# GpSimd multiplies two rounds' states by C in one instruction, and makes five inflows of 32

## The edit

GpSimd multiplies the states of two neighbouring rounds by their two C rows in one instruction of 128 x 1600 elements, after the second of the two scans; the states lie in one ring tensor so that two rounds are one operand. The C rows are loaded in pairs, into three slots of two rows. In a group of 32 rounds GpSimd makes the inflows of rounds 5, 11, 19, 25 and 31, where it made those of rounds 7, 15, 23 and 31; VectorE makes eleven instead of twelve. The B rows have two slots. To find room, the first weights share one tensor with the last C pair and the tokens of y. The very last product stays on VectorE.

```diff
--- before.py
+++ after.py
@@ -58,8 +58,9 @@
 RING = 10
 SEG = DIRS * Q * (CT // CP)
 STEPS = SEG * N
-C_SLOTS, B_SLOTS = 4, 1
-POOL_EVERY, POOL_AT = 8, 7
+PAIR = 2
+C_PAIRS, B_SLOTS = 3, 2
+POOL_AT = (5, 11, 19, 25, 31)
 SUM_LAG, GATE_AT, SKIP_AT = 5, 5, 12
 TURNED_AT, TURN_EVERY = 0, 2
 TURN_DTU_AT, COPY_DTU_AT = (12, 15), (13, 17)
@@ -131,7 +132,7 @@
 
 
 def on_pool(i):
-    return i % POOL_EVERY == POOL_AT
+    return i % N in POOL_AT
 
 
 def turned_in(i):
@@ -248,10 +249,12 @@
 
         mixing = ExitStack()
         row_sel = sb("row_sel", [96, N], BF16, scope=mixing)
-        wx_sb = [sb(f"wx{d}", [P, CT, R + 2 * N], scope=mixing) for d in range(DIRS)]
-        wdt_or_y = sb("wdt_or_y", [P, DIRS * DI], scope=mixing)
-        wdt_sb = [wdt_or_y[2 * N:2 * N + R, d * DI:(d + 1) * DI] for d in range(DIRS)]
-        y_tok = wdt_or_y[0:L, 0:BQ * CP * P]
+        wx_size, y_size = CT * (R + 2 * N), BQ * CP * P
+        first_w = sb("first_w", [P, PAIR * TQ + y_size], scope=mixing)
+        wx_sb = [first_w[:, d * wx_size:(d + 1) * wx_size].rearrange("p (c e) -> p c e", c=CT) for d in range(DIRS)]
+        wdt_sb = [first_w[2 * N:2 * N + R, DIRS * wx_size + d * DI:DIRS * wx_size + (d + 1) * DI] for d in range(DIRS)]
+        last_c_pair = first_w[:, 0:PAIR * TQ].rearrange("p (n t) -> p n t", n=PAIR)
+        y_tok = first_w[0:L, PAIR * TQ:PAIR * TQ + y_size]
         diag_d = [sb(f"diag_d{d}", [P, CT, P], scope=mixing) for d in range(DIRS)]
         vec_sb = [sb(f"vec{d}", [P, CT, VEC], scope=mixing) for d in range(DIRS)]
         neg_a = [sb(f"neg_a{d}", [P, CT * N], scope=mixing) for d in range(DIRS)]
@@ -278,8 +281,9 @@
         xn_flat = xn_tok[:].rearrange("p b d -> p (b d)")
         x_rows = xn_flat[0:2 * N + R, 0:T]
         b_rows, rank_sb = x_rows[0:N], x_rows[2 * N:]
-        states = [sb(f"states{r}", [P, W], scope=mixer) for r in range(RING)]
-        c_row = [sb(f"c_row{r}", [P, TQ], scope=mixer) for r in range(C_SLOTS)]
+        states_ring = sb("states", [P, RING, CP, TQ], scope=mixer)
+        states = [states_ring[:, r, :, :].rearrange("p c t -> p (c t)") for r in range(RING)]
+        c_pair = [sb(f"c_pair{r}", [P, PAIR, TQ], scope=mixer)[:] for r in range(C_PAIRS - 1)] + [last_c_pair]
         b_row = [sb(f"b_row{r}", [P, TQ], scope=mixer) for r in range(B_SLOTS)]
         sb_decay = [sb(f"sb_decay{r}", [P, W], scope=mixer) for r in range(SB_DECAYS)]
 
@@ -473,7 +477,7 @@
         parts_ready = sem("parts_ready")
         b_bank_ready = sem("b_bank_ready")
         rows_stored = sem("rows_stored")
-        c_row_in = [sem(f"c_row_in{r}") for r in range(C_SLOTS)]
+        c_pair_in = [sem(f"c_pair_in{r}") for r in range(C_PAIRS)]
         b_row_in = [sem(f"b_row_in{r}") for r in range(B_SLOTS)]
         pool_inflow_ready = sem("pool_inflow_ready")
         decay_ready = sem("decay_ready")
@@ -603,7 +607,7 @@
                 sp.dma_start(win_sb[d][:], winT[d].rearrange("(k p) e -> p k e", p=P)).then_inc(win_in[d], 16)
                 sp.dma_start(vec_sb[d][:], vec[d]).then_inc(vec_in, 16)
             for d in range(DIRS):
-                sp.dma_start(wx_sb[d][:], wxT[d].rearrange("(c p) e -> p c e", p=P)).then_inc(mixw_in, 16)
+                sp.dma_start(wx_sb[d], wxT[d].rearrange("(c p) e -> p c e", p=P)).then_inc(mixw_in, 16)
                 sp.dma_start(wdt_sb[d], wdtT[d]).then_inc(mixw_in, 16)
                 sp.dma_start(wout_sb[d][:], woutT[d].rearrange("(c p) e -> p c e", p=P)).then_inc(mixw_in, 16)
             sp.dma_start(wfuse_sb[:], wfuseT.rearrange("(k p) e -> p k e", p=P)).then_inc(mixw_in, 16)
@@ -619,8 +623,17 @@
                 sp.dma_start(to[:], rows_dram[d][which, n:n + 1, chunk(q)].rearrange("o t -> (o t)")
                              .partition_broadcast(P)).then_inc(signal, 16)
 
+            def load_c_pair(m):
+                d, q, _, n = place(PAIR * m)
+                r = m % C_PAIRS
+                if m >= C_PAIRS:
+
+                    sp.wait_ge(product_ready, m - C_PAIRS + 1)
+                sp.dma_start(c_pair[r], rows_dram[d][1, n:n + PAIR, chunk(q)].partition_broadcast(P)
+                             ).then_inc(c_pair_in[r], 16)
+
             def load_b_row(i):
-                slot = i // POOL_EVERY % B_SLOTS
+                slot = (POOL_STEPS[i] - 1) % B_SLOTS
                 load_row(b_row[slot], b_row_in[slot], 0, i)
 
 
@@ -628,18 +641,17 @@
             job_result(sp, JOBS[LAST_OF_MIXER][0])
             sp.wait_ge(rows_stored, 16 * DIRS)
             sp.wait_ge(soft_ready, DIRS * CT)
-            load_b_row(POOL_AT)
+            pool_rounds = [i for i in range(STEPS) if on_pool(i)]
+            for i in pool_rounds[:B_SLOTS]:
+                load_b_row(i)
             for i in range(STEPS):
-                if i >= C_SLOTS:
-
-                    sp.wait_ge(product_ready, i - C_SLOTS + 1)
-                load_row(c_row[i % C_SLOTS], c_row_in[i % C_SLOTS], 1, i)
-                ahead = i + POOL_EVERY
-                if on_pool(ahead) and ahead < STEPS:
-                    if ahead // POOL_EVERY >= B_SLOTS:
-
-                        sp.wait_ge(pool_inflow_ready, ahead // POOL_EVERY - B_SLOTS + 1)
-                    load_b_row(ahead)
+                if i % PAIR == 0:
+                    load_c_pair(i // PAIR)
+                turn = POOL_STEPS[i]
+                if on_pool(i) and B_SLOTS <= turn < len(pool_rounds):
+
+                    sp.wait_ge(pool_inflow_ready, turn - B_SLOTS + 1)
+                    load_b_row(pool_rounds[turn])
 
             job_result(sp, ("mix", DIRS - 1, B // 2 - 1))
             for w_dram, w_sbuf in ((wqT, wq_sb), (wkT, wk_sb), (wvT, wv_sb), (woT, wo_sb)):
@@ -756,28 +768,29 @@
 
             def pool_inflow(i):
                 d, q, cp, _ = place(i)
-                turn = i // POOL_EVERY
+                turn = POOL_STEPS[i] - 1
                 pool.wait_ge(b_row_in[turn % B_SLOTS], 16 * (turn // B_SLOTS + 1))
                 if i >= RING:
 
                     pool.wait_ge(y_summed, i - RING + 1)
-                nc.gpsimd.tensor_tensor(states[i % RING][:].rearrange("p (c t) -> p c t", c=CP),
+                nc.gpsimd.tensor_tensor(states[i % RING].rearrange("p (c t) -> p c t", c=CP),
                                         dtu[d][:, cp * CP:(cp + 1) * CP, chunk(q)],
                                         b_row[turn % B_SLOTS][:].unsqueeze(1).broadcast_to([P, CP, TQ]), ALU.mult
                                         ).then_inc(pool_inflow_ready, 1)
 
-            def state_times_c(i):
-                pool.wait_ge(c_row_in[i % C_SLOTS], 16 * (i // C_SLOTS + 1))
-                pool.wait_ge(scan_done, i + 1)
-                st = states[i % RING][:].rearrange("p (c t) -> p c t", c=CP)
-                nc.gpsimd.tensor_tensor(st, st, c_row[i % C_SLOTS][:].unsqueeze(1).broadcast_to([P, CP, TQ]),
-                                        ALU.mult).then_inc(product_ready, 1)
+            def states_times_c(m):
+                i, rounds = PAIR * m, min(PAIR, STEPS - 1 - PAIR * m)
+                pool.wait_ge(c_pair_in[m % C_PAIRS], 16 * (m // C_PAIRS + 1))
+                pool.wait_ge(scan_done, i + rounds)
+                st = states_ring[:, i % RING:i % RING + rounds, :, :]
+                c = c_pair[m % C_PAIRS][:, 0:rounds, :].unsqueeze(2).broadcast_to([P, rounds, CP, TQ])
+                nc.gpsimd.tensor_tensor(st, st, c, ALU.mult).then_inc(product_ready, 1)
 
             pool.wait_ge(dtu_ready, DIRS * CT)
-            for i in range(STEPS - 1):
-                if on_pool(i + POOL_AHEAD) and i + POOL_AHEAD < STEPS:
-                    pool_inflow(i + POOL_AHEAD)
-                state_times_c(i)
+            for m in range(STEPS // PAIR):
+                if on_pool(PAIR * m + POOL_AHEAD):
+                    pool_inflow(PAIR * m + POOL_AHEAD)
+                states_times_c(m)
 
             def split_into(part, raw, done, count):
 
@@ -1416,7 +1429,7 @@
                 if s and n == 0:
                     pe.wait_ge(y_copied, 2 * s)
                 if i < STEPS - 1:
-                    pe.wait_ge(product_ready, i + 1)
+                    pe.wait_ge(product_ready, i // PAIR + 1)
                 else:
                     pe.wait_ge(last_product, 1)
                 if s < SEG - 1:
@@ -1465,7 +1478,7 @@
 
             for i in range(STEPS + SUM_LAG):
                 if i < STEPS and on_dve(i):
-                    for j in range(i + 1, min(i + POOL_EVERY, STEPS)):
+                    for j in range(i + 1, STEPS):
                         if on_dve(j):
                             b_row_bank(j)
                             break
@@ -1981,13 +1994,13 @@
                 if i >= RING:
 
                     dve.wait_ge(y_summed, i - RING + 1)
-                nc.vector.tensor_tensor(states[i % RING][:].rearrange("p (c t) -> p c t", c=CP),
+                nc.vector.tensor_tensor(states[i % RING].rearrange("p (c t) -> p c t", c=CP),
```

(9 more changed lines are left out.)

## The program it belongs to

```python
def step(h, ins):
    dt_t, B_t, C_t, u_t = ins
    dA = jnp.exp(dt_t[..., None] * A)
    h = dA * h + (dt_t * u_t)[..., None] * B_t[:, None, :]
    y = jnp.einsum('bdn,bn->bd', h, C_t)
    return (h, y)
_, ys = jax.lax.scan(step, h0, xs)
```

## The kernel as it stood

| | before |
|---|---|
| time, median of 3 runs | 1039.06 us (1037.4 to 1039.62) |
| profiled execution, its own time | 1043.35 us |
| its span | 1041.6 us |
| busy in the span: VectorE, GpSimd | 880.1 us, 680.1 us |
| busy in the span: TensorE, ScalarE | 871.0 us, 817.8 us |
| C multiply on GpSimd (L773), 255 instructions | 472.9 us |
| inflows on GpSimd (L764), 32 instructions | 61.0 us |
| inflows on VectorE (L1984), 96 instructions | 92.6 us |

### One profiled run, no edit

The page is one execution under the profiler, slowest core; times in us unless marked ns, Lnnn a source line. Parts: engine busy times, 40 slices in busy tenths (PEclk is TensorE's granted clock), DMA queues, the critical chain, the costliest instruction groups (busy, mean ns, idle before and its releaser), DMA issues.

```text
span 1041.6 us, 19632 instructions
## 1 busy us (share of the span) xinstructions
PE 871.0 (84%) x7068; PEld 729.0 (70%) x7068; DVE 880.1 (84%) x1082; ACT 817.8 (79%) x1804; POOL 680.1 (65%) x432
## 2 busy tenths in 40 slices
PE   5996676767878878778787899888989899999995
PEld 3543666757757777677776566667767689899995
DVE  6799999999999999999999998857777754566663
ACT  3899999999999999999999892356676655577773
POOL 2001999999999999999999994664211026244433
PEclk9987899998999989999899999979999989899998
DMA  6001444444444444434544441330100009999952
GB/s 202 9 8 45 104 112 111 112 112 113 112 113 112 111 112 113 111 113 111 112 111 111 110 111 40 129 103 16 31 2 3 1 22 318 357 361 366 364 114 54
DMA packets 88184, 124.24 MB, mean 119 GB/s; under 512 B 11243, under 2 KB 81128, under 8 KB 88072
## 3 DMA queue, kind: packets, MB, share of 16 engines
q1 hardware_dynamic: 83976, 116.83, 39.2%
q0 software_dynamic: 4112, 6.16, 3.1%
HBM read 116.73 MB, written 7.86 MB: 120 GB/s over the span
## 4 chain that ended last, share of the span: by engine, by line
PE 41%; DVE 29%; issue 13%; ACT 12%; DMA 3%; DVEq 0%; POOLq 0%; POOL 0%; ACTq 0%
DVE states L2006 18%; PE ps L1290 11%; PE ps L1797 6%; DVE states L1984 5%; PE ps L1426 4%; PE ps L1273 4%; PE ps L1432 3%; PE ps L1582 3%; PE ps L1378 2%; ACT xT L1061 2%; DMA sums<-y_tile,token_of 2%; PE ps L1569 2%; ACT sb_decay L1069 2%; PE ps L1598 1%; ACT ps L1069 1%
## 5 line engine op out<-in xcount | busy, mean ns | idle before, releaser
L773 POOL TENSOR_TENSOR states<-states,c_row 128x800 f32<-128x800 f32 x255 | 472.9, 1894 | 84.8 <-DVE states L2006 84.7
L1426 PE MATMUL ps<-ident,states 128*100 128x128 f32 x1792 | 234.3, 280 | 7.1 <-ACT wdt_or_y L1044 7.1
L2006 DVE TENSOR_TENSOR_SCAN states<-sb_decay,ps 128x800 f32<-128x800 f32 x128 | 231.7, 1810 | 1.2 <-ACT sb_decay L1069 1.0
L2006 DVE TENSOR_TENSOR_SCAN states<-ps,states 128x800 f32<-128x800 f32 x128 | 230.2, 1798 | 1.1 <-ACT ps L1069 1.1
L1061 ACT ACTIVATE xT<-xn_tok,xT 100x256 f32<-100x256 f32 x512 | 216.6, 494 | 1.4 <-PE ps L1378 1.2
L1426 PEld LDWEIGHTS ps<-ident,states 128*100 128x100 f32 x1792 | 206.0, 132 | 14.1 <-ACT wdt_or_y L1044 8.3
L1378 PE MATMUL ps<-ident,xT 100*128 100x100 f32 x1024 | 118.7, 262 | 101.8 <-DVE states L2006 96.3
L1378 PEld LDWEIGHTS ps<-ident,xT 100*128 100x128 f32 x1024 | 99.7, 148 | 134.4 <-issue 115.0
L1069 ACT ACTIVATE ps<-dt,neg_a 128x396 f32<-128x396 f32 x256 | 141.2, 583 | 32.9 <-DVE states L2006 31.9
L1069 ACT ACTIVATE sb_decay<-dt,neg_a 128x396 f32<-128x396 f32 x256 | 144.7, 613 | 4.7 <-DVE states L2006 4.7
L1156 ACT ACTIVATE probs<-ps,neg_max 100x361 f32<-100x361 f32 x128 | 70.8, 561 | 43.6 <-DVE neg_max L2138 43.6
(11 more groups left out here) (280 smaller groups left out, 1654.5 us busy)
## 6 DMA issues: line engine op xcount, KB each, us to landing
c_row<-rows SPq DMA_DIRECT2D x256, 200.0 KB, 3.1
w_tile<-in_w SPq DMA_DIRECT2D x40, 1024.0 KB, 9.8
b_row<-rows SPq DMA_DIRECT2D x32, 200.0 KB, 3.2
ctx<-in_ctxT SPq DMA_DIRECT2D x8, 361.0 KB, 3.7
win<-in_winT SPq DMA_DIRECT2D x2, 1024.0 KB, 10.5
shared_raw<-in_w SPq DMA_DIRECT2D x2, 1024.0 KB, 6.0
wout<-in_woutT SPq DMA_DIRECT2D x2, 512.0 KB, 6.7
side_sums<-blank_rows SPq DMA_DIRECT2D x8, 128.0 KB
```

The costliest lines, as they stand in the source:

```text
L773: nc.gpsimd.tensor_tensor(st, st, c_row[i % C_SLOTS][:].unsqueeze(1).broadcast_to([P, CP, TQ]), ALU.mult).then_inc(product_ready, 1)
L1426: mm = nc.tensor.matmul(y_at(b, j), states[i % RING][:, at:at + L], ident[:], start=(n == 0 and b % 2 == 0 and j == 0), stop=(n == N - 1), ...
L2006: nc.vector.tensor_tensor_scan(st, rates, inflows, 0.0, ALU.mult, ALU.add).then_inc(scan_done, 1)
```

## On the chip

Slower: a run takes 1.5% more time than it did.

The changed kernel takes 1056.82 us, the median of six runs (1053.86 to 1059.97), against 1039.34 us of the kernel before, six runs: the ratio of the runs is put at 1.0151, with a 95% interval of 1.0122 to 1.0179. It is slower by about 1.5%; the two medians are 17.5 us apart. The six runs of the changed kernel lie in two groups of three, near 1054 and near 1059.8 us, and the profiled one (1059.48 us) is of the upper group; why there are two is open.

A forecast was written before the change was run, and what follows sets the result against it. The longer of VectorE and GpSimd was to bound the 256 rounds: GpSimd, saving 0.45 us per 32 rounds, 3.6 us in all, against some tenths to 1 us at start and end. Forecast 1036 us, range 1030 to 1045.

The forecast's parts named there:

- the longer of VectorE and GpSimd sets the pace: In the 256 rounds, both engines were busy 70.00 of 70 us, so whichever is longer after the change bounds them.
- VectorE saves 0.88 us with the inflow it gives up in 32 rounds: State loop: one of VectorE's twelve inflows goes, leaving 65.76 of 66.64 us; 7 us over eight groups if GpSimd kept up.
- a pair of multiplies costs about 3.56 us from start to start: GpSimd in the rounds: 1600 elements at 2.125 ns each last 3.59 us, 0.19 us less than two instructions.
- GpSimd is then the longer engine and 32 rounds take 66.2 us: State loop: sixteen pairs at 3.56 us and five inflows at 1.851 us; 0.45 us less per 32 rounds, 3.6 us in all.
- VectorE waits for some of GpSimd's inflows: In the rounds, with GpSimd the longer engine, VectorE was to wait for some of its inflows; no separate size given.
- the start costs some tenths to 1 us: Start, where the first pair waits for two scans, and end of the rounds: some tenths to 1 us against the gain.
- the loads of C rows in pairs and of the second B slot cost nothing: Row loads: C rows in pairs and the second B slot move only loads that nobody waited for.
- The strongest way to the other side: GpSimd pair at 3.68 us by the bias-add line: 32 rounds 68.1 us, about 1050 us; slower by over 0.2% given 0.26.

## Afterwards

### Why the prediction was wrong

The forecast was 1036 us, 3 us faster; the kernel took 1056.82 us, 17.5 us longer than before by the medians. The main cause of the measured outcome is where the change puts GpSimd's first inflow of a group: round 5 instead of round 7. VectorE makes an inflow from a B row that TensorE has put into a PSUM bank, and in TensorE's program the row for one VectorE inflow is loaded in the iteration of the VectorE inflow before it. The change moves VectorE's inflows from rounds 5 and 9 to rounds 7 and 9, and so round 9's row goes behind TensorE's sum of round 0, which waits for the copy of the last group's y. VectorE waits for that row at each of the seven borders between groups, 12.9 us in all, where it waited 0.9 us for rows before. Two runs show that the place of the inflow is the cause, and not the pairs or the fifth inflow. With the five inflows put at rounds 7, 13, 19, 25 and 31 and all else of the change kept, the kernel took 1039.12 us, beside 1040.26 us of the kernel before. With the old kernel's first inflow alone moved to round 5, with no pair and no fifth inflow, it took 1054.18 us.

- That the longer of VectorE and GpSimd sets the pace: this is the step that failed. It added up each engine's own work and put at nothing what the new choice of rounds does to a third engine, TensorE, which feeds VectorE. VectorE waited 12.9 us for TensorE's rows, and in the changed kernel VectorE and GpSimd both stand idle for about 3 of 70 us. A count of work is a lower bound, and here the order of TensorE's work lay above it.
- That VectorE saves 0.88 us with the inflow it gives up in 32 rounds, 7 us in all: right in size, an inflow of the changed kernel takes 0.88 us from its start to that of the next scan too. The waits took back more than that.
- That a pair of multiplies costs about 3.56 us from start to start: right. Two neighbouring pairs of the changed kernel start at 301.47 and 305.02 us, 3.55 us apart, so the line drawn through multiplies of 800 and subtractions of 2048 elements gave the fixed part of an instruction rightly.
- That GpSimd is then the longer engine and 32 rounds take 66.2 us: right in size where the stall is away. With the first inflow at round 7, 66.31 us were measured, against 66.6 us before.
- That VectorE waits for some of GpSimd's inflows: right, 4.8 us in fourteen waits of at most 0.4 us in the changed kernel. They were meant as part of GpSimd's pace, and not as a cost of their own.
- That the start costs some tenths to 1 us: too small. With the first inflow at round 7, GpSimd was 1.7 us later relative to the first scan, which ate most of the 2 us gained in the groups. Without the stall the idea brought 1 us in the medians, and the ratio 0.9987 (0.9965 to 1.001) cannot be told from no change.
- That the loads of C rows in pairs and of the second B slot cost nothing: right, no wait of VectorE or GpSimd in the rounds of the changed kernel ended with a load.
- The strongest way to the other side that was named, a pair of 3.68 us and a time of about 1050 us, did not happen. The time came out on that side by a mechanism that was not among the rivals.

The loss has two parts, which the runs part roughly. Loading round 9's row one iteration earlier, with GpSimd still at round 5, brought the time from 1056.82 to 1044.84 us; in the traces the rounds lost 6.1 of the 13.0 us by which they had grown. The rest, 4 us over the kernel before in the medians and 6.9 us in the rounds of the trace, goes with TensorE's wait of 2.1 us instead of 1.2 us for the copy of y and the slow work after it; VectorE then waits 7.1 us in six places for transposes. This second part is read from the traces: no run changed that wait or TensorE's clock by itself. How much of each stall is the low clock stays open for the same reason. At one border of the changed kernel the granted clock was 0.58, and the pieces ahead of the row took 1.55 us longer than at the full clock, out of the 2.07 us that VectorE waited.

### What to carry to other kernels

When work moves from one engine to another, look at a third engine that feeds both: its program order follows the schedule, and one instruction can end up behind a wait that has nothing to do with it. Check this where the steady pattern breaks (the border of a group, the first round after a copy), since a window of steady rounds says nothing about it. Adding up busy time gives the lower bound of the new time; to forecast the time itself, follow at least one border through the new order.

### What the runs showed of the hardware

The fixed part of a GpSimd multiply can be read off: 800 elements in 1.894 us and 1600 in 3.60 us leave 0.19 us for the instruction and 2.13 ns for an element. The Trainium skill, GPSIMD Engine Reference, section "Elementwise — side-by-side cycle accounting", has 4497 ns for a tensor_tensor add of 2048 f32 elements on this engine. The trace of the kernel before agrees, with 4546 ns for a subtraction and 4569 and 4736 ns for two bias adds of that size.

TensorE's granted clock fell behind the longer wait for the copy of y every time, and behind the shorter one only sometimes. In the 7.7 us from the end of that wait, at the first six borders, it was 0.56 to 0.80 at all 18 borders of the three kernels with GpSimd's first inflow at round 5, where TensorE waits 2.08 us. It was 0.60 to 0.81 at 11 of the 18 borders of the three with round 7, where TensorE waits 1.19 us, and 1.00 at the other 7. The windows before and after that wait's end at one border, in the changed kernel and in the one with five inflows and GpSimd at round 7, and the window after it in the kernel before (window, its length, busy us of TensorE, its weight loads, VectorE, ScalarE and GpSimd with counts, the granted clock, the share of the DMA engines, GB/s):

```profile
311.00:316.80 5.80, 2.94 (x28) 2.53 (x26) 5.48 (x5) 5.73 (x13) 5.80 (x3) 1.00 0.42 124
316.80:324.50 7.70, 6.97 (x38) 6.49 (x39) 5.63 (x4) 6.26 (x14) 7.70 (x3) 0.58 0.50 123
```

```profile
305.00:311.20 6.20, 3.61 (x33) 3.07 (x32) 6.20 (x5) 6.14 (x14) 6.20 (x3) 1.00 0.55 131
311.20:317.60 6.40, 5.75 (x53) 5.21 (x54) 6.40 (x5) 6.40 (x16) 6.40 (x3) 1.00 0.34 106
```

```profile
311.20:316.80 5.60, 5.39 (x36) 4.97 (x37) 5.60 (x5) 5.60 (x14) 5.60 (x4) 0.70 0.47 115
```

A clock of 0.58 is a stretch mostly at 1.2 GHz, the lower of the two levels: in the changed kernel eight transposes take 1.56 instead of 0.88 us and a sum 1.91 instead of 1.04 us, 1.55 us together out of the 2.07 us that VectorE waits there. The Trainium skill, TensorE: Matmul & The Clock Gate, section "What's actually happening", says that the half rate is the default and that activity lifts it; the trace agrees in so far as the low clock, 0.58, follows TensorE's wait of 2.09 us. In the kernel before the clock also fell, to 0.70 at this border, and VectorE did not wait, because its row had been loaded at 307.42; so the low clock alone does not make the stall. What the stall would be with the clock held up was not tried.
